# A two-layer routed network on one core: result rows in a ring of twelve, longer clears between GpSimd's scatters, and a reordered head of the second layer

## What was changed

The ring of result rows `y_row` shrinks from 24 places to 12, each place with its own semaphore; GpSimd no longer waits for earlier results before it sends one, and VectorE waits for result r - 12 before it writes result r. The cleared tile `pause` grows from 128 to 256 columns. Block 0's sum `x1` is made behind result 63 in place of 66, and its turn on TensorE stands two slots earlier. The table of the second layer's first slots is made inside the recurrence's last block, ahead of that block's gates, and no longer in two halves around the first shared slot. The additions of blocks 5 to 7 move to one earlier place. The scatters of the second layer's block 5 come earlier, the scatters of blocks 6 and 7 no longer wait for earlier ones, and the last `rstd` is computed behind the third scatter of block 6. `rstd` of block 0 moves behind the first layer's last result.

```diff
--- before.py
+++ after.py
@@ -77,7 +77,7 @@
 ROW = D + 2
 PAD_ROWS = E * REGION
 PAD_DEST = 1.0e6
-ROWS_RING, OUT_RING, OUT_MARKS = 18, 24, 12
+ROWS_RING, OUT_RING = 18, 12
 AHEAD, ACT_LAG, DOWN_LAG = 3, (3, 2), (5, 4)
 STATE_RING, SILU_RING, ACT_RING = 4, 3, 4
 
@@ -102,13 +102,14 @@
 GAP_FILL = 20
 
 
-VAR_STEP = 5
-ONE_AT = {0: (1,), 1: (4,)}, {0: (2, 3), 2: (5,), 3: (6,), 4: (7,)}
+VAR_STEP = 4
+ONE_AT = {0: (1,), 1: (4,)}, {0: (2, 3), 1: (5, 6, 7)}
 
 
 def scatter_step(m):
 
-    return min(2 * STEPS + 3 + 2 * m, STEPS * NB)
+    last = m - (SPLIT - 1) * NT * TOPK
+    return 2 * STEPS + 3 + 2 * m if last < 0 else STEPS * (NB - 1) + 1 + 3 * last // 2
 
 
 POST_AT = {"logits": 3, "one": 4, "two": 5, "gates": 8, "rows": 9, "ranks": 11, "blocks": 14, "slots": 16}
@@ -131,8 +132,7 @@
     return [r for r in rows if r < LAYER_SLOTS[1]]
 
 
-FIRST_X1_AT, FIRST_TURN_AT = 66, ALL_SLOTS + 3
-FIRST_STD_AT = 69
+FIRST_X1_AT, FIRST_TURN_AT = 63, ALL_SLOTS + 1
 HELD_ROWS = ALL_SLOTS // ROWS_RING * ROWS_RING + -(-BLK // ROW)
 
 
@@ -140,7 +140,10 @@
 FIRST_OUT = 2
 
 
-PAUSE = 128
+PAUSE = 256
+
+
+LAST_STD_BEHIND = 3
 
 
 def b_use(n):
@@ -347,7 +350,7 @@
             by_layer(s) for s in ("turned", "state_ready", "up_ready", "slot_act", "act_turned", "act_copied", "result_ready", "y_ready")]
         one_added, summed = sem("one_added"), sem("summed")
         rows_in = [sem(f"rows_in{s}") for s in range(ROWS_RING)]
-        results_out = [sem(f"results_out{s}") for s in range(OUT_MARKS)]
+        results_out = [sem(f"results_out{s}") for s in range(OUT_RING)]
         parts1_in = [sem(f"parts1_in{n}") for n in range(NB)]
         dve_chain, scatter_go = sem("dve_chain"), sem("scatter_go")
 
@@ -412,8 +415,8 @@
 
             def results_landed(layer, count):
 
-                for s in range(OUT_MARKS):
-                    sp.wait_ge(results_out[s], 16 * (earlier(layer, s, OUT_MARKS) + ring_uses(s, OUT_MARKS, count)))
+                for s in range(OUT_RING):
+                    sp.wait_ge(results_out[s], 16 * (earlier(layer, s, OUT_RING) + ring_uses(s, OUT_RING, count)))
 
             def load_parts(n):
                 sp.dma_start(parts[:, n, :, :], result_rows[1][n]).then_inc(parts1_in[n], 16)
@@ -511,7 +514,7 @@
                 ring = 2 + layer
                 q = n % ring
                 sent = tiles_on(layer, q, n) + t
-                if layer and t:
+                if layer and t and n < SPLIT:
                     pool.wait_ge(scattered[layer][q][k], 16 * sent)
                 pool.indirect_dma_start(regions[layer], bass.IndirectOffsetOnAxis(ap=poss[layer][q][:, t, k:k + 1], axis=0),
                                         hrows[layer][:, q, t, k, :], None).then_inc(scattered[layer][q][k], 16)
@@ -543,12 +546,10 @@
 
             def send_result(layer, r):
 
-                s, mark = r % OUT_RING, r % OUT_MARKS
-                if r >= OUT_MARKS:
-                    pool.wait_ge(results_out[mark], 16 * (earlier(layer, mark, OUT_MARKS) + r // OUT_MARKS))
+                s = r % OUT_RING
                 pool.wait_ge(y_ready[layer], layer * SHARED_SLOTS + r + 1)
                 pool.indirect_dma_start(results[layer], bass.IndirectOffsetOnAxis(ap=y_dest[:, s:s + 1], axis=0),
-                                        y_row[:, s, :], None).then_inc(results_out[mark], 16)
+                                        y_row[:, s, :], None).then_inc(results_out[s], 16)
 
             pool.wait_ge(sfac_ready, 3)
             for n in range(1, POOL_FACTORS):
@@ -557,21 +558,19 @@
             for g in range(NG):
                 scatter0(g)
             for r in range(LAYER_SLOTS[0]):
-                if r == FIRST_STD_AT:
-                    inv_std(0)
                 rest()
                 send_result(0, r)
             m = 0
             for i in range(1, NB):
-                if i > 1:
-                    inv_std(i - 1)
+                inv_std(i - 1)
                 while m < SPLIT * NT * TOPK and scatter_step(m) < STEPS * (i + 1) + VAR_STEP:
                     scatter1(m)
                     m += 1
-            inv_std(NB - 1)
             for r in range(LAYER_SLOTS[1]):
                 for i, at in enumerate(SCATTER_AT):
                     if at == r:
+                        if i == LAST_STD_BEHIND:
+                            inv_std(NB - 1)
                         rest()
                         scatter1(SPLIT * NT * TOPK + i)
                 rest()
@@ -1043,8 +1042,7 @@
                 s, q = r % OUT_RING, layer * SHARED_SLOTS + r
                 dve.wait_ge(result_ready[layer], q + 1)
                 if r >= OUT_RING:
-                    mark, uses = r % OUT_MARKS, (r - OUT_RING) // OUT_MARKS + 1
-                    dve.wait_ge(results_out[mark], 16 * (earlier(layer, mark, OUT_MARKS) + uses))
+                    dve.wait_ge(results_out[s], 16 * (earlier(layer, s, OUT_RING) + r // OUT_RING))
                 row, y = rows[layer][:, r % ROWS_RING, :], y_row[:, s, :]
                 gate, result = row[:, D:D + 1], result_ps[:, q % 2, 0:D]
                 if layer == 0:
@@ -1067,11 +1065,11 @@
                         write_table(1)
                     if j >= lag:
                         gate_result(0, j - lag, experts[k - lag])
+                    if j - lag == FIRST_X1_AT:
+                        add_one(0)
+                        sum_x1(0)
                 for j in range(LAYER_SLOTS[0] - lag, LAYER_SLOTS[0]):
                     gate_result(0, j, experts[k - (LAYER_SLOTS[0] - 1 - j)])
-                    if j == FIRST_X1_AT:
-                        add_one(0)
-                        sum_x1(0)
 
             def add_one(n):
 
@@ -1122,6 +1120,8 @@
                     logits1(i - 1)
                     choose(1, i - 1)
                     multiply(i - 1, 1)
+                    if i == NB - 1:
+                        make_table(2)
                     gates(1, i - 1, (i - 1) % 3)
                 for n in ONE_AT[1].get(i, ()):
                     add_one(n)
@@ -1166,14 +1166,12 @@
 
             def slots1():
                 lag, last = DOWN_LAG[1], NB - 1
-                sum_table(2)
                 for q in range(SHARED_SLOTS + LAYER_SLOTS[1]):
                     if q == POST_AT["ranks"]:
                         positions(1, last, last % 3)
                         find_ends(3)
                     multiply_slot(q)
                     if q == 1:
-                        write_table(2)
                         add_shared(last - 1, (last - 1) % 2)
                     if q == 2:
                         variance1(last, last % 2)
```

## The computation

```python
def _L0_ffn_ref(x, Wg, bg, W1, b1, W2, b2):      # x: the conditioned rows (a polynomial of x)
    ...
    vals, idx = jax.lax.top_k(probs, K)          # E, K = 8, 2
    ...
    h = jax.nn.gelu(jnp.einsum('bsd,edh->besh', x, W1) + b1[None, :, None, :], approximate=False)
    out = jnp.einsum('besh,ehd->besd', h, W2) + b2[None, :, None, :]
    y = jnp.einsum('bse,besd->bsd', gates, out)
...
    def step(prev_h, xp_t):                      # layer 1: a recurrence over the 128 steps
        next_h = jnp.tanh(xp_t + prev_h @ Wh)
...
        out = _swiglu(xf, sWg, sWu, sWd)         # layer 1: a shared expert and 2 of 8
        for e in range(NUM_EXPERTS):
            out = out + w[:, e:e + 1] * _swiglu(xf, Wg[e], Wu[e], Wd[e])
...
    x = x + _L0_ffn_ref(_L0_cond_ref(fside_BxS_0, cond_1024, x, L0_cond_coeffs), ...)
    x = x + _L1_ffn_ref(_L1_cond_ref(x, cond_1024, L1_cond_Wx, L1_cond_Wh, L1_cond_b), ...)
```

## The kernel as it stood

| what | before |
|---|---|
| median of 3 runs | 533.4 us (531.98 to 535.55) |
| the profiled execution's own time | 533.25 us |
| its span | 531.4 us |
| mean granted TensorE clock | 0.892 |
| busy: TensorE | 426.3 us (80%) |
| busy: VectorE | 338.1 us (64%) |
| busy: GpSimd | 332.1 us (62%) |
| busy: ScalarE | 206.7 us (39%) |
| chain of waits: TensorE / VectorE / GpSimd | 60% / 11% / 8% |

### One profiled run, no edit

The page is one execution under the profiler, slowest core; times in us unless marked ns, Lnnn a source line. Parts: engine busy times, 40 slices in busy tenths (PEclk is TensorE's granted clock), DMA queues, the critical chain, the costliest instruction groups (busy, mean ns, idle before and its releaser), DMA issues.

```text
span 531.4 us, 10404 instructions
## 1 busy us (share of the span) xinstructions
PE 426.3 (80%) x2428; PEld 336.1 (63%) x2428; DVE 338.1 (64%) x1299; ACT 206.7 (39%) x660; POOL 332.1 (62%) x511
## 2 busy tenths in 40 slices
PE   4797984676987777978999999997787699988850
PEld 3475554454766566756687788874676487777740
DVE  5888694663555555557367777786776365655682
ACT  1112130332554554554555455452333254444420
POOL 1467888888666666765026666655637776676671
PEclk9798585677799999889999999997987999999995
DMA  6991111153322222451022111113212332222745
GB/s 159 304 327 56 42 46 45 46 138 84 92 83 72 72 73 79 108 192 36 0 92 80 41 42 36 42 36 91 77 46 65 98 86 81 70 81 68 274 112 180
DMA packets 48153, 49.80 MB, mean 94 GB/s; under 512 B 8628, under 2 KB 37247, under 8 KB 47967
## 3 DMA queue, kind: packets, MB, share of 16 engines
q1 hardware_dynamic: 38680, 30.46, 21.3%
q0 software_dynamic: 8640, 17.84, 10.1%
q10 hardware_dynamic: 774, 0.84, 0.6%
HBM read 27.99 MB, written 21.12 MB: 92 GB/s over the span
## 4 chain that ended last, share of the span: by engine, by line
PE 60%; DVE 11%; issue 10%; POOL 8%; DMA 3%; another core or an unknown queue 2%; ACT 2%; SPq 1%; DVEq 0%; POOLq 0%; ACTq 0%
PE banks L1272 51%; POOL regions L516 6%; PE banks L1276 6%; PE banks L1361 3%; POOL pause L506 2%; DVE y_row L1054 1%; DVE y_row L1051 1%; DMA parts<-results 1%; DVE state_lo L1143 1%; POOL results L550 1%; DMA base<-in_x 1%; ACT silu_row L714 1%; DVE act_row L1150 1%; DVE silu_row L1039 1%
## 5 line engine op out<-in xcount | busy, mean ns | idle before, releaser
L550 POOL DMA_INDIRECT results<-y_row,y_dest x142 | 139.2, 981 | 80.7 <-DVE y_row L1054 46.8
L516 POOL DMA_INDIRECT regions<-first_w,pos x64 | 62.4, 975 | 46.6 <-ACT hT L655 23.3
L516 POOL DMA_INDIRECT regions<-parts,pos x64 | 65.6, 1025 | 18.3 <-issue 9.7
L637 ACT COPY act_col<-banks 128x256 f32<-128x256 f32 x146 | 54.4, 372 | 37.1 <-PE banks L1276 27.3
L1272 PE MATMUL banks<-first_w,act_col 128*128 x284 | 48.8, 297 | 22.9 <-DVE y_row L1054 17.9
L714 ACT ACTIVATE silu_row<-banks 128x256 f32<-128x256 f32 x75 | 29.0, 387 | 83.2 <-PE banks L1272 65.0
L1276 PE MATMUL banks<-const_sb,act_row 128*128 128x128 f32 x292 | 59.3, 287 | 0.9 <-issue 0.5
L1150 DVE TENSOR_TENSOR act_row<-silu_row,banks 128x256 f32<-128x256 f32 x75 | 31.3, 418 | 43.8 <-issue 21.2
L1272 PEld LDWEIGHTS banks<-first_w,act_col 128*128 128x128 f32 x284 | 40.1, 204 | 28.7 <-issue 28.7
L655 ACT ACTIVATE hT<-banks,pcol 128x32 f32<-128x32 f32 x128 | 36.9, 288 | 53.6 <-PE banks L1272 46.6
L1276 PEld LDWEIGHTS banks<-const_sb,act_row 128*128 128x128 f32 x292 | 43.0, 150 | 22.1 <-issue 6.1
(11 more groups left out here) (192 smaller groups left out, 880.0 us busy)
## 6 DMA issues: line engine op xcount, KB each, us to landing
parts<-results SPq DMA_DIRECT2D x16, 512.0 KB, 4.3
hT<-regions SPq DMA_DIRECT2D x71, 65.0 KB
wgu<-regions SPq DMA_DIRECT2D x71, 65.0 KB
results<-y_row,y_dest POOLq DMA_INDIRECT x142
base<-in_x SPq DMA_DIRECT2D x12, 128.0 KB, 3.2
out<-base SPq DMA_DIRECT2D x20, 64.0 KB
regions<-const_sb SPq DMA_DIRECT2D x18, 65.0 KB
first_w<-in_L_ffn_W SPq DMA_DIRECT2D x1, 1024.0 KB, 8.0
```

Source lines behind the costliest of these rows:

```text
L516: pool.indirect_dma_start(regions[layer], bass.IndirectOffsetOnAxis(ap=poss[layer][q][:, t, k:k + 1], axis=0), hrows[layer][:, q, t, k, :] ...
L550: pool.indirect_dma_start(results[layer], bass.IndirectOffsetOnAxis(ap=y_dest[:, s:s + 1], axis=0), y_row[:, s, :], None).then_inc(results ...
L637: nc.scalar.copy(act_col[:, j % ACT_RING, :], act_turned_ps[:, j % 2, 0:HID]).then_inc(act_copied[layer], 1)
```

## A guess before measuring

It took GpSimd's scatters and clears (42 to 90 us), ScalarE's idling in the first layer's tail and TensorE's at the second layer's head as setting the end: 533.4 + 3.2 + 1.1 - 2.0 - 1.0 = 534.7 us, range 530.0 to 539.0.

## On the chip

Change in run time: -4.7%.

The change made the kernel faster: 504.91 us median of ten runs (502.88 to 509.14) against 531.79 us for the kernel before beside them (525.67 to 536.49), a ratio of 0.9533 with a 95% interval of 0.9487 to 0.958. The profiled execution of after took 502.11 us.

A forecast was written before the change was run, and what follows sets the result against it.

The forecast's parts named there:

- the longer clear adds time: GpSimd's clears cost 0.10 us more each: 32 ahead of the first layer's slots add 3.2 us, 11 awaited by results 1.1 us.
- The ring of twelve should bind nothing.: Result ring: no binding wait, because GpSimd's period of 1.5 to 1.6 us is shorter than a slot's 1.9 us.
- Block 0's sum, 2.0 us off: First layer's tail: sum three results earlier removes most of ScalarE's 2.52 us idle, but its additions stand between results; 2.0 us off.
- The second layer's head, 1.0 us off: Earlier table and scatters could take TensorE's 2.15 us idle, but VectorE's work is moved, not removed; 1.0 us off.
- The strongest way to a miss: Slower end: a clear of twice the columns takes twice 219 ns, so 43 clears add 9.4 us, giving 539.8 us.

## Review

### Why the prediction was wrong

It said 534.7 us, no change that counts, with a range of 530.0 to 539.0 us; measured were 504.91 us against 531.79 us, 4.7% less.

**The main cause** is the longer clear between two of GpSimd's scatters. With 256 columns in place of 128 and nothing else changed, the kernel took 516.61 us against 542.43 us on the same chip, ratio 0.9553 (0.9476 to 0.9631); the whole change has 0.9533 (0.9487 to 0.958). With everything but the clear the ratio is 0.9885 (0.9775 to 0.9996).

Scatters that follow each other closely hold up TensorE's semaphore updates (the signals by which another engine learns that a result is there), and so the engines that wait for TensorE. With a clear of one column the trace has the updates of two transposes 13 us behind their modelled end, once GpSimd's row of scatters had ended; ScalarE started then, and the kernel took 556.69 us, 3.4% more than before. With the second layer's result scatters left out, that layer's slots took 111.9 us in place of 134.9 us. The break between scatters is when most updates get through, and the longer clear is a longer break. It is not the columns written in it that matter: with two clears of one column in place of one of 128, a break of 0.90 us in place of 0.50 us, the first layer's slots took 105.5 us in place of 127.2 us.

By which path inside the chip a scatter holds the updates up is not shown by any run here. The Trainium skill's page "SBUF — State Buffer", section "SBUF: two separate sides", says that only the port pair shared by VectorE and GpSimd causes contention among engines and that TensorE waits for no one. No run here tests the ports; the 13 us show that what waits for TensorE does wait while GpSimd scatters.

**The step that failed: "the longer clear adds time", 3.2 + 1.1 us.** The prediction took 32 clears ahead of the first layer's slots and 11 that results wait for as plain delay, 0.10 us each. The price of one clear was right (326 - 219 = 107 ns measured). In the routing the first gated result came 1.8 us later (120.4 to 122.2 us), but it came at 122.3 us with the short clears too, in the run without the second layer's result scatters, so this cost is not clear of chance. From the last gated result to the end it was 17.7 us before, 17.1 us after and 17.7 us with the longer clear alone: nothing of the 1.1 us is seen. In place of a cost, the two stages of slots became shorter, from 127.2 to 106.4 us and from 134.9 to 125.1 us, which is 30.6 of the 31.1 us that the span lost. The sum went wrong because a clear was taken as work alone. The profile of before held a sign against that: in the first layer's slots VectorE and ScalarE waited 25.4 and 24.9 us for TensorE, up to 2.7 us at a time, with no instruction of TensorE running long, and VectorE 13.0 us for a "remote" releaser, a wait behind which the profile finds no instruction, though the kernel runs on one core. Those waits were read as the slots' own pace, 1.9 us a slot.

**"The ring of twelve should bind nothing."** It bound next to nothing, but not for the reason given, that GpSimd's period is shorter than a slot's 1.9 us. In the first layer of the kernel after a slot took 1.52 us on the mean (106.4 / 70), a little less than GpSimd's period of 1.57 us. When VectorE wrote the last result GpSimd had ten still to send, and the ring has twelve places; VectorE waited for a landing once, for 1.4 us. That it was enough is partly luck.

**Block 0's sum, 2.0 us off.** ScalarE's wait of 2.52 us is gone. From the last gated result to the first step of the recurrence it was +0.5 us before (247.6 to 248.1) and -0.7 us after (228.6 to 227.9), 1.2 us gained; with everything but the longer clear it was +0.3 us (251.4 to 251.7), 0.2 us gained. The term was too large.

**The second layer's head, 1.0 us off.** From the recurrence's last step to the first gated result it was 23.2 us before (355.6 to 378.8) and 22.2 us after (335.9 to 358.1): 1.0 us. The same stretch took 22.3 to 23.4 us in the five runs that left its order as before, so the gain is hardly more than their spread. The table was 4.1 us earlier, but the first rows were turned no sooner after that step: as the prediction argued, VectorE's work had only been moved.

On top of the longer clear, the rest of the change gives no more than the two intervals hide, at most 1.4% of the time (0.9631 - 0.9487).

**The strongest way to a miss** that the prediction named was a slower kernel, 539.8 us with clears of twice the price; on the faster side it had about 530 us. A gain of 5% had its chance within the 0.13 for over 1% faster, and no mechanism behind it.

### What to carry to other kernels

When engines wait for TensorE's results longer than its instructions last, or the profile names a "remote" releaser on a single core, look at what GpSimd does at that moment: scatters in close succession can be the cause although nobody waits for them. Then a pause on GpSimd is a size to be tuned: here 1, 128, 256 and 384 columns gave 1.034, 1, 0.955 and 0.962 of the time, too short a break holding up the other engines and too long a one making GpSimd's backlog the limit. (256 and 384 columns cannot be told apart: 0.9476 to 0.9631 and 0.9562 to 0.9678.) Before work on an engine that is off the chain of waits is priced as a cost, ask what ends the stalls on the chain.

### What was not expected of the hardware

Less work on GpSimd made the kernel slower: with one-column clears it was busy for 304.3 us in place of 332.1 us, and the kernel took 3.4% longer. During the first layer's slots before, 1% of TensorE's semaphore updates arrived between 0.8 and 1.3 us after a scatter's start, though 36.6 of 127.2 us lie there. TensorE's granted clock in the first layer's slots was 0.92 on the mean before, between its two levels of 1.2 and 2.4 GHz, with TensorE waiting between slots; with the longer clear it was 1.00, the upper level. The higher clock is not needed for short slots: with two clears of one column they took 105.5 us at a granted clock of 0.92.
